# A new order of all engines from the first tile to attention's first rows, with the core's own blocks first

**Profile.** How to read it: one execution, slowest core, us unless ns; L and a number is a source line. 1 busy time by engine, 2 the same in 40 slices (tenths; PEclk the granted TensorE clock), 3 DMA queues, 4 the chain that set the end, 5 groups by cost and what they waited for, 6 DMA issues and landing times.

```text
span 281.5 us, 4153 instructions; the slowest of 8 cores (277.1 to 281.5 us)
## 1 busy us (share of the span) xinstructions
PE 238.4 (85%) x1425; PEld 154.7 (55%) x1425; DVE 197.3 (70%) x458; ACT 163.3 (58%) x266; POOL 72.3 (26%) x76
## 2 busy tenths in 40 slices
PE   2899395659799999899737899998989899789994
PEld 1474174347667776676402556654555465465772
DVE  0479998882679979887926888898878400266874
ACT  3567876674679658587431215455464776236871
POOL 1015685941422239940010900000000000010042
PEclk9999567997999999999955659999999999769999
DMA  5960000000000079211241620000000000000000
GB/s 126 299 218 0 2 0 2 0 0 0 0 2 0 14 100 210 73 53 51 72 109 41 131 57 3 1 4 1 3 2 1 5 1 2 0 2 0 0 0 37
DMA packets 8724, 11.42 MB, mean 41 GB/s; under 512 B 912, under 2 KB 6768, under 8 KB 8448
## 3 DMA queue, kind: packets, MB, share of 16 engines
q1 hardware_dynamic: 7960, 10.50, 14.6%
q0 software_dynamic: 336, 0.46, 1.0%
q10 hardware_dynamic: 408, 0.20, 0.3%
HBM read 6.62 MB, written 0.26 MB: 24 GB/s over the span
## 4 chain that ended last, share of the span: by engine, by line
PE 54%; DVE 23%; issue 9%; ACT 6%; DMA 5%; POOL 2%; SPq 1%; DVEq 0%; ACTq 0%
PE pair L1330 7%; PE pair L1312 6%; PE pair L1286 5%; PE pair L774 4%; PE pair L776 3%; PE pair L775 3%; PE pair L867 3%; DVE gated_lo L834 3%; PE pair L1316 3%; PE pair L859 2%; PE pair L860 2%; DVE work L1361 2%; DMA c_tm<-in_tm 2%; DMA QL<-c_tm 2%; PE pair L254 2%
## 5 line engine op out<-in xcount | busy, mean ns | idle before, releaser
L1438 ACT ACTIVATE under_gated<-pair 128x1024 f32<-128x1024 f32 x40 | 40.3, 1024 | 35.4 <-PE pair L1316 27.2
L1361 DVE CUSTOM_DVE_ANT_0 work<-pair,c_at 128x512 bf16<-128x512 f32 (+1 forms) x64 | 32.5, 554 | 6.9 <-PE pair L1286 6.1
L807 DVE TENSOR_TENSOR work<-work,pair 128x1024 f32<-128x1024 f32 (+1 forms) x25 | 29.4, 1178 | 9.8 <-PE pair L785 6.4
L796 ACT ACTIVATE work<-pair,c_f 128x512 f32<-128x512 f32 x48 | 30.1, 682 | 7.8 <-PE pair L776 7.6
L816 ACT ACTIVATE gated_hi<-work 128x1024 fp32r<-128x1024 f32 (+1 forms) x25 | 25.5, 1026 | 9.2 <-DVE work L807 6.5
L834 DVE TENSOR_TENSOR gated_lo<-work,gated_hi 128x1024 fp32r<-128x1024 f32 (+1 forms) x23 | 30.2, 1321 | 0.5 <-ACT gated_hi L816 0.4
L1286 PE MATMUL pair<-KK,QL 108*128 108x512 bf16 (+1 forms) x64 | 23.3, 418 | 4.5 <-DMA QL<-c_tm 3.8
L1312 PE MATMUL pair<-QL,KK 110*128 110x256 bf16 (+1 forms) x128 | 24.1, 271 | 0.4 <-DMA QU<-work 0.4
L657 POOL TENSOR_TENSOR h_lo<-X,h_hi 128x256 fp32r<-128x256 f32 x2 | 1.4, 724 | 85.0 <-ACT h_hi L653 85.0
L859 PE MATMUL pair<-gated_hi,w_hi 128*128 128x512 f32 x48 | 23.1, 482 | 0.0
L1330 PE MATMUL pair<-under_gated,VS 128*32 128x256 f32 (+1 forms) x384 | 22.3, 350 | 0.1
(11 more groups left out here) (209 smaller groups left out, 490.9 us busy)
## 6 DMA issues: line engine op xcount, KB each, us to landing
QL<-in_W SPq DMA_DIRECT2D x2, 1024.0 KB, 11.7
KK<-in_key_rows SPq DMA_DIRECT2D x1, 2048.0 KB, 17.0
KK<-under_h SPq DMA_DIRECT2D x12, 128.0 KB
QL<-REL SPq DMA_DIRECT2D x12, 80.0 KB
c_cm<-in_cm SPq DMA_DIRECT2D x1, 640.0 KB, 7.4
c_at<-in_at SPq DMA_DIRECT2D x1, 513.0 KB, 13.0
X<-in_x SPq DMA_DIRECT2D x4, 128.0 KB, 5.6
QU<-REL SPq DMA_DIRECT2D x12, 40.0 KB
```

Of the source, the lines that this page charges most:

```text
L796: ins = e.activation(R[s % 2][:, k, :], self.z_ps[s % 2][:, k, :], ACT.Relu, bias=at_col["b1"][:, ex * HB + k:ex * HB + k + 1])
L807: e.tensor_tensor(HGT[s % 2][:, ks, :], R[s % 2][:, ks, :], self.g_ps.unsqueeze(1).to_broadcast([P, ks.stop - ks.start, CH]), ALU.mult).th ...
L1361: ins = e.tensor_tensor_reduce(dump[no % 2][i][:, 0:n], bk[:, c0:c0 + n], at_col["mask"][:, CH - n:], 1.0, 1e8 * NEG, ALU.add, ALU.max, dst)
L1438: e.activation(PR[n % NPR], s_ps[n % 2][:, :, :], ACT.Exp).then_inc(A["exps"], 1)
```

**Old kernel.**

| | us |
|---|---|
| median of 3 executions (lowest, highest) | 281.6 (281.13, 281.69) |
| the profiled execution's own time | 283.35 |
| span of its slowest core (of all: 277.1 to 281.5) | 281.5 |
| TensorE busy, products | 238.4 (85%) |
| VectorE busy | 197.3 (70%) |
| ScalarE busy | 163.3 (58%) |
| GpSimd busy | 72.3 (26%) |

**Computes.**

```python
x = x + time_and_channel_mix(_layernorm(x))     # wkv scan over tokens, then squared-relu mix
x = x + ffn(_layernorm(x))                      # 8 experts, hidden 256, best 2 gates, W1, b1, W2, b2
x = x + attention(_layernorm(x))                # 16 heads of 8, relative bias, causal mask
x = x + ffn(_layernorm(x))                      # the same expert weights

# in attention
attn = einsum('bhnd,bhmd->bhnm', q, k) * scale + rel[None]
attn = softmax(where(mask, -inf, attn))
# in ffn
h = relu(einsum('btd,edh->beth', x, W1) + b1)
out = einsum('bte,betd->btd', gate_topk, einsum('beth,ehd->betd', h, W2) + b2)
```

**Patch.**

- The orders of all four engines are written anew. All 16 steps of the first experts, the first half's norm, keys and queries ahead of attention are in the sorted lists; the loop is gone.
- W1 is loaded ahead of two packs of constants, and its high and low parts are made in the first tiles (the low parts still on GpSimd). The low parts of W2 are made on VectorE, just ahead of the first expert steps. W1 and W2 have semaphores of their own.
- The norm ahead of attention puts the core's own block first in each pair of blocks, by two centring products (one of the two matrices is zero) in place of one; the blend on VectorE is gone, and the queries' product reads every second block.
- With that order, the first block of each pair has the triangle mask on all cores, and the second is masked wholly or not at all: that comes from two more rows of the query and key operands, and its mask product is gone.
- The copy of the bias rows for the upper queries is issued later, behind the first half's keys and queries; GpSimd's bias parts are in its sorted list.

```diff
+MASK0 = REL0 + 3 * SW
+MAX0 = MASK0 + 2
 def pe_centre(self, e, c):
 ...
+                if self.own_first:
+                    ps, blocks = (t.rearrange("p (a two n) -> p a two n", two=2, n=P) for t in (self.cent_ps(c), self.src(c)))
+                    for side in range(2):
+                        for k, part in enumerate(("centre_even", "centre_odd")):
+                            m = e.matmul(ps[:, :, side, :], at_col[part], blocks[:, :, (side + k) % 2, :], start=(k == 0),
+                                         stop=(k == 1), skip_group_check=True)
+                    m.then_inc(self.centred, 1)
+                    return
 ...
 def pe_z(self, e, s):
-                if s == 0:
-                    e.wait_ge(w_split, NWP)
+                if s < E and ex % HALF == 0:
+                    e.wait_ge(w1_split, 1 + ex // HALF)
 ...
 def act_relu(self, e, s):
-                elif self is f1:
-                    e.wait_ge(cm.xa, NT - 1)
 ...
 def pe_y_hi(self, e, s):
+                if s < E and ex % HALF == 0:
+                    e.wait_ge(w2_split, 1 + ex // HALF)
 ...
+        def weights_lo(e, i, split):
             raw, hi, lo = weight_parts[i]
             e.wait_ge(w_hi, i + 1)
-            e.tensor_tensor(lo, raw, hi.bitcast(F32), ALU.subtract).then_inc(w_split, 1)
+            e.tensor_tensor(lo, raw, hi.bitcast(F32), ALU.subtract).then_inc(split, 1)
+        def pool_weights_lo(e, i):
+            weights_lo(e, i, w1_split)
+        def dve_weights_lo(e, i):
+            weights_lo(e, 2 + i, w2_split)
 ...
+        def mask_rows(e, dst, q0, n, loaded):
+            e.dma_start(dst[MASK0:MAX0].rearrange("p a b n -> p (a b) n"),
+                        w["query_rows"][:, q0:q0 + n].unsqueeze(1).to_broadcast([2, NH, n])).then_inc(loaded, 16)
 ...
-        def dve_own(e, h):
-            ln4.wait_done(e, h + 1)
 ...
-            blend(e, HO[:, h * HQ:(h + 1) * HQ], H[:, h * CH:(h + 1) * CH], h, A["own_h"])
 def pe_queries(e, h, ps=q_first, made=A["q_mm"]):
-            e.wait_ge(A["own_h"], 2 * (h + 1))
-            e.matmul(ps[:, 0:HQ], wq[:, 0, :], HO[:, h * HQ:(h + 1) * HQ], start=True, stop=True).then_inc(made, 1)
+            ln4.wait_done(e, h + 1)
+            own_h = H[:, h * CH:(h + 1) * CH].rearrange("p (s two n) -> p s two n", two=2, n=P)[:, :, 0, :]
+            e.matmul(ps[:, 0:HQ], wq[:, 0, :], own_h, start=True, stop=True).then_inc(made, 1)
 ...
 def pe_attention(e):
-                        masked = kb >= 4 * half
+                        masked = kb >= 4 * half and kb % 2 == 0
 ...
 SyncE
             load_packed(e, "f")
+            e.dma_start(w1_raw, w["W1"]).then_inc(s_w1, 16)
             load_packed(e, "cm")
             load_packed(e, "rel")
-            e.dma_start(w1_raw, w["W1"]).then_inc(s_w, 16)
-            e.dma_start(w2_raw, w["W2"]).then_inc(s_w, 16)
+            e.dma_start(w2_raw, w["W2"]).then_inc(s_w2, 16)
 ...
 ScalarE
-                    (ln1.act_affine, 7.77, 10.39, 15.68, 29.06), (tm.act_sigmoid, 11.80, 16.28, 21.53, 32.86),
 ...
-                    (tm.act_inverse, 22.73, 28.08, 36.16, 45.38), (act_weights_hi, 27.13, 29.51, 31.21, 39.75),
 ...
-            f1.act(e, {10: [(ln4.act_square, 0)], 12: [(ln4.act_scale, 0)], 13: [(ln4.act_affine, 0)], 15: [(act_keys, 0)]}, F1_LOOP)
-            act_queries(e, 0)
-            act_query_rows(e)
+                    (ln1.act_affine, 8.52, 9.50, 13.70, 18.32), (act_weights_hi, 11.80, 12.75, 20.70, 21.65),
 ...
+                    (ln4.act_square, 105.07), (ln4.act_scale, 110.79), (ln4.act_affine, 114.95), (act_keys, 121.17),
+                    (act_queries, 124.60), (act_query_rows, 124.61)):
 ...
 GpSimd
-                    (cm.pool_residual, 27.06, 36.48, 39.27, 48.41), (pool_weights_lo, 28.18, 32.38, 34.48, 42.90),
 ...
+                    (pool_weights_lo, 12.90, 16.09), (tm.pool_exponent, 15.24, 21.41, 31.01, 36.60),
 ...
 TensorE
-            f1.pe(e, {9: [(ln4.pe_centre, 0)], 11: [(ln4.pe_var, 0)], 14: [(pe_keys, 0)], 15: [(pe_queries, 0)]}, F1_LOOP)
+                    (ln4.pe_centre, 103.14), (ln4.pe_var, 105.80), (pe_keys, 120.10), (pe_queries, 123.96)):
 ...
 VectorE
-            f1.dve(e, {12: [(ln4.dve, 0)], 14: [(dve_own, 0)], 15: [(dve_keys, 0)]}, F1_LOOP)
-            f1.dve_add(e, 1)
-            dve_queries(e, 0)
+                    (dve_weights_lo, 65.72, 69.27), (f1.dve_turned, 73.72, 103.35),
 ...
+                    (f1.dve_hid_lo, 79.35, 82.03, 84.44, 85.71, 90.06, 92.47, 96.66, 98.70, 108.24, 109.79, 115.10, 118.47, 121.11, 123.95, 128.25, 129.52),
+                    (f1.dve_add, 101.99, 132.11), (ln4.dve, 112.70), (dve_keys, 122.25), (dve_queries, 126.23)):
```

More of the change, by code:

```diff
@@ L87 @@
     "f": [("gate", E), ("b1", E * HB), ("order", E), ("b2rep", P), ("b2_at", 2)],
-    "at": [("wqkv", 3 * P), ("wo", P), ("mask", CH), ("own", 2)],
+    "at": [("wqkv", 3 * P), ("wo", P), ("mask", CH), ("own", 2), ("centre_even", P), ("centre_odd", P)],
     "rel": [("rel", NH * S), ("grid_own", NOWN)],
-    "bits": [("ident16", P), ("mask_t", 2 * P), ("pick_e", E)],
+    "bits": [("ident16", P), ("mask_t", P), ("pick_e", E)],
 }
@@ L203, in build @@
         s_c = {g: sem(f"c_{g}_loaded") for g in PACKED}
-        s_w = sem("expert_weights_loaded")
+        s_w1, s_w2 = sem("expert_w1_loaded"), sem("expert_w2_loaded")
         padded = sem("h_padded")
@@ L220, in __init__ @@
             def __init__(self, tag, n, src, dst, src_ready, banks, twice=False, affine=None, keep=None,
-                         bank_free=None, after=None, bufs=None, width=TC, var_banks=None):
+                         bank_free=None, after=None, bufs=None, width=TC, var_banks=None, own_first=False):
+                self.own_first = own_first
                 self.width, self.var_banks = width, var_banks
@@ L502, in build @@
             RL = [cut(IN_KK, FB * TC).rearrange("p (m n) -> p m n", m=FB) for _ in range(2)]
-            SG = [cut(i, 2 * TC).rearrange("p (a n) -> p a n", a=2) for i in (WORK, IN_KK)]
+            SG = [cut(i, 2 * TC).rearrange("p (a n) -> p a n", a=2) for i in (IN_KK, IN_KK)]
             LG = [cut(IN_KK, TC) for _ in range(2)]
@@ L615, in build @@
         w_hi = sem("expert_weights_hi")
-        w_split = sem("expert_weights_split")
+        w1_split, w2_split = sem("expert_w1_split"), sem("expert_w2_split")
         b2_split = sem("b2_split")
@@ L877, in build, with pe @@
             LEAD = 3
[L879 to L890, removed]
+            def pe(self, e):
+                for s in range(2):
+                    self.pe_z(e, s)
+                for q in range(self.nch):
+                    self.pe_turn(e, q)
+                self.pe_spread(e, 0)
+                for s in range(2, self.LEAD):
+                    self.pe_z(e, s)
+                self.pe_spread(e, 1)
+                for s in range(self.steps):
                     if s + self.LEAD < self.steps:
@@ L894, in pe @@
                         self.pe_spread(e, s + 2)
-                    for work, arg in between.get(s, ()):
-                        work(e, arg)
                     self.pe_y_hi(e, s)
@@ L902, in pe, with act @@
                     self.pe_y_lo(e, s)
[L904 to L907, removed]
+            def act(self, e):
+                self.act_relu(e, 0)
+                for s in range(self.steps):
                     if s + 1 < self.steps:
@@ L910, in act, with dve @@
                     self.act_hid_hi(e, s)
[L911 to L919, removed]
+            def dve(self, e):
+                for q in range(self.nch):
+                    self.dve_turned(e, q)
+                self.dve_gate(e, 0)
+                for s in range(self.steps):
                     if s + 1 < self.steps:
@@ L976, in act_rel, with pool_rel @@
             e.activation(RF[g], bank[rel_bank[g]], ACT.Copy, scale=GRID_SCALE).then_inc(rel_read, 1)
-        def pool_rel(e, g):
+        def pool_rel(e, n):
+            g, i = divmod(n, 4)
             f, p3 = RF[g], REL3[g]
[L981 to L988, removed]
+            if i == 0:
+                e.wait_ge(rel_read, g + 1)
+                e.tensor_scalar(p3[:, 0, :], f, 1.0, 1.0, ALU.mult, ALU.mult).then_inc(rel_chain, 1)
+                return
+            e.wait_ge(rel_chain, 3 * g + i)
+            if i == 1:
+                e.tensor_tensor(f, f, p3[:, 0, :], ALU.subtract).then_inc(rel_chain, 1)
+            elif i == 2:
+                e.tensor_scalar(p3[:, 1, :], f, 1.0, 1.0, ALU.mult, ALU.mult).then_inc(rel_chain, 1)
+            else:
+                e.tensor_tensor(p3[:, 2, :], f, p3[:, 1, :], ALU.subtract).then_inc(rel_done, 1)
         PR = [under_gated[:, i * 2 * CH:(i + 1) * 2 * CH].rearrange("p (a n) -> p a n", a=2) for i in range(NPR)]
@@ L1017, in build @@
         ATTT = H[:, 0:NOWN]
-        a_names = ("own_h", "own_x", "k_mm", "k_hi", "k_split", "q_mm", "q_f32", "q_split", "vs", "prep", "v_mm", "q0_ld", "q_ld", "q1_ld", "q2_ld",
```

(119 more changed lines are left out.)

31 lines of the change are left out of this document (4 added, 27 removed).

**Effect.** Slower: a run takes 1.7% more time than it did.

The changed kernel took 286.7 us (median) against 281.5 us for the kernel before on the same chip: a ratio of 1.0174, 95% interval 1.015 to 1.0199. It is 1.7% slower, clear of the noise though under 2%, where 272 us had been forecast. The profiled executions took 286.53 us (span 284.6) and 283.35 us (span 281.5).

What follows compares the result with a forecast made beforehand. The prediction took TensorE to bound most expert steps and attention, and VectorE's chain the time mix. Its gains, 3 (collisions) + 3.5 (passage) + 3 (masks) = 9.5 us, gave 272 us, with 265 to 278 in 8 of 10.

Steps and rivals of the forecast that it cites:

- the weights' subtractions: Time mix on VectorE: four GpSimd subtractions for low weight parts collide with VectorE's work; moving two gains 2 to 4 us, middle 3.
- 4 us of collisions taken away: Time mix: about 4 us of VectorE's collisions with GpSimd's subtractions removed, up to 2 us given back in new places.
- Of the rest of the new order I expect nothing: Rewritten engine orders, beyond the removed collisions: no gain, since TensorE is the limit through most of the expert steps.
- TensorE as the limit through the expert steps: Expert steps: TensorE bounds most of them, so the rest of the new order was counted at nothing.
- The passage to attention: Last expert product to first maxima product: query rows' transfer done in time, passage of 9.75 us shrinks by 3.5 us.
- The 64 mask products less: Attention on TensorE: 64 of 128 mask products go, 0.06 us each, 3.8 us in all, of which 3 remain.
- The named way to a slower time: First tiles: W1's low parts on GpSimd and ScalarE's early copies delay all engines, losing 8 to 10 us, about 283 us.
- the 6.5 forecast: Passage to attention and attention itself: 3.5 us from the shorter passage and 3 us from fewer mask products.
- the first part: Stretch ahead of the passage to attention: 3 us gained from fewer VectorE collisions with GpSimd's subtractions in the time mix.

**Why the prediction was wrong.**

The main cause: the change let GpSimd make the attention's bias parts while VectorE made the expert gates of the second of the two token chunks. Twelve of the 22 small gate operations lasted until an operation of GpSimd's ended, 0.45 to 1.18 us each in place of 0.16 to 0.29, and as gate operations wait for one another, the chain grew from 4.84 to 14.15 us. The expert steps of the second chunk cannot go on without those gates. Putting back the single wait of the bias parts for the gates took the changed kernel from 286.7 to 278.87 us, and taking that wait out of the kernel before took it from 281.55 to 288.81 us. About the same cost appears in both directions, 7.8 and 7.3 us; the chain itself changed by 7.5 and 5.5 us. The stall also has a second price, which is inside these numbers: from 114 to 118 us, behind it, TensorE's granted clock was 0.50, and the next norm's centre product took 3.75 us there, 1.96 us at a clock of 1.00 with the wait put back.

On what a page states: the Trainium skill, page "SBUF — State Buffer", section "Who interferes with whom", says that a VectorE operation with two inputs in SBUF contends with a GpSimd operation that reads SBUF, and that the one issued second is blocked until the first has finished, while a reduction has no part in this. The trace agrees: a two-input operation that began 0.21 us after one of GpSimd's ended with it (106.33 and 106.29 us), and the reduction at 101.92 us kept its 0.19 us beside a GpSimd operation from 101.70 to 102.36 us.

Point by point:

- The prediction counted this contention for the weights' subtractions only, as 3 us gained (4 us of collisions taken away, of which its rows show one of 2.0 us, less some given back). At the first chunk's first gate operation the changed kernel was 5.9 us ahead (67.86 against 73.73; 5.0 in medians over the cores). The scans of the last three tiles met no subtraction any more; one scan of the first took 1.27 us beside one. How much of the lead is due to that and how much to the rest of the new order was not tried.
- "Of the rest of the new order I expect nothing" is the step that failed; what it put at nothing cost 7.8 us. GpSimd's bias parts had been moved, and their wait for the gates dropped, in the same change. The collision that the prediction had read from the scan (2.75 us beside a subtraction, 0.75 alone) was not looked for there. It cost more there: the scan paid it once, the chain of 22 short operations twelve times, for nearly each of the 13 bias operations that GpSimd ran meanwhile.
- The prediction also took TensorE as the limit through the expert steps, so that other engines' delays would hide. TensorE stood 1.8 us up to 107.5 us for a product's low part that VectorE made between the gates, and 4.1 us up to 113.7 us for the gates; ScalarE stood 13.5 us for the norm behind them.
- The passage to attention, forecast at 3.5 us less, gave 2.35 us (9.00 to 6.65 us from the last add of the experts to the first maxima on VectorE). The mechanism held: the query rows' transfer no longer ends that wait, the norm does; the size was 1.1 us too large.
- The 64 mask products less were forecast at 3 us. On the profiles' slowest cores the time from the first maxima to the end fell by 3.0 us (132.9 to 129.9), but that agreement is luck: the 132.9 us are those of one core of the kernel before with a lower granted clock, and the medians over the eight cores fell by 1.3 us only (131.2 to 129.9). The masks alone were not tried.
- The named way to a slower time, the early W1 holding up the first tiles, did not come true: the first scan of the time mix began only 1 us later (17.86 against 16.81 us), and the lead at the first gates was 5.9 us.

With the wait put back, 278.87 us is still 7 us above the forecast. In medians over the eight cores, the passage and what follows gave 3.6 us there of the 6.5 forecast, and the first part, forecast to win 3 us, lost 1.2 us by the last add of the experts (138.61 to 139.83), although it was 4.9 us ahead at the first gates. On the slowest cores the second chunk's gates began at 99.57 us, later than the 97.73 of the kernel before, though the first chunk's sum was added at 106.29 instead of 114.39 us. That the late gates cost the lead is argued, not shown: an order that moved them forward took 282.31 us, and in its trace other steps waited longer (ScalarE 10.4 us for VectorE's gated products in place of 4.1). Why the lead went stays open. Moving the norm ahead of attention behind the second spread (286.34 us) and issuing the query transfers later from ScalarE (287.29 us) gave no gain against 286.7 us.

**What to carry to other kernels.**

When work moves on GpSimd, look at what VectorE does in its new time, not only in its old: here a long scan lost 2.0 us, and a chain of tiny dependent operations on the critical path over 6 us. A wait between two engines that share no data may be there to keep them apart in time; before it is dropped, run the kernel with that wait alone removed. A lead won early is worth only what the next stage's slowest input lets through, so follow each chunk's inputs to the end of the stage before counting it. And before a difference between two traces is called a gain, compare it on all cores: the slowest one may be slow for a reason of its own.

**What the runs showed of the hardware.**

How a collision looked: in the gate chain, on 4 to 64 columns, VectorE's operation and GpSimd's ended within 0.1 us of each other (the longer scan, from 33.77 to 36.52 us, ended 0.56 us after GpSimd's subtraction of 33.62 to 35.96 us). Operations on 4 columns (a scalar addition with one tile as input, 0.16 us alone) were held too: one took 1.13 us at 99.77 us in the kernel before without its wait, where GpSimd's operation ran from 99.71 to 100.87 us. On the same trace a reciprocal of the same size, at 100.93 us beside GpSimd's operation from 100.84 to 101.46 us, took its usual 0.18 us. It went the other way as well: in the changed kernel one of GpSimd's operations of 0.62 us took 1.57 us at 106.37 us, beside a VectorE operation on 1024 columns that had begun at 106.25 us.
